# A one-core decoder layer: the first two heads' rows read straight from DRAM in blocks of 16 partitions and split in place, and context products of 512 columns spread over the fill

## The chip, the cores and the metric

One of the eight cores of a Trainium2 chip runs the kernel; the other seven are idle. The metric is the device time of one execution in microseconds (us). The kernel before takes 926.01 us, the median of 3 runs that lie between 922.55 and 927.5 us.

## The reference, cut to what matters

A decoder layer over 2048 rows of 256 columns: self-attention with 16 heads of 16 columns, a normalisation, cross-attention by Fourier correlation with 1601 context rows, a normalisation, an int8 feed-forward product, a normalisation. The change touches the start of the self-attention, and the projection of the context rows.

```python
def attn(inputs, rotation_params, entangle_params):          # inputs [1, 2048, 256]
    x = inputs.reshape(B, T, 16, 16).transpose(0, 2, 1, 3)
    q = x * rotation_params[None, :, None, :]
    k = x * entangle_params[None, :, None, :]
    scores = jnp.einsum('bhid,bhjd->bhij', q, k) / 4.0
    out = jnp.einsum('bhij,bhjd->bhid', softmax(scores), x)
    return out.transpose(0, 2, 1, 3).reshape(B, T, 256)

x = layernorm(x + attn(x, rotation_params, entangle_params))
k = ctx @ Wk + bk;  v = ctx @ Wv + bv                         # ctx [1601, 256]
...
```

## The kernel before, in words

**Precision.** Queries and keys are f32, but TensorE multiplies them as fp32r, which is cheaper and keeps fewer bits. So each query and key row is split into a high part (rounded to fp32r) and a low part (the rest), and the three products that matter are stacked along the contraction: a ring tile of a head holds 16 rows each of (high, low, high) keys against (high, high, low) queries, 48 rows, twice (partitions 0 to 47 and 64 to 111), and two rows more for the maxima of the score rows (`K_PARTS`, `Q_PARTS`, `ROWS`, `KROWS`, `GROUP`).

**Units.** A unit is one block of 128 rows of one head (queries in the first pass, keys in the second) against all 2048 of the other side; there are 16 heads x 16 units. Two passes run over each head. The first, `maxima` (PE, line 405) and `reduce_max` (DVE, line 1006), makes scores of 128 queries x 1024 keys (half a unit, two matmuls of 512 columns) and takes their row maximum out of PSUM; two PSUM slots alternate. The second, `scores` (line 429), `exps` (ACT, line 683) and `values` (line 440), makes scores again with the maximum subtracted by the two extra rows, takes exp, and multiplies by the values. The first pass runs `AHEAD` = 21 units ahead of the second. Those 21 units, 42 half-unit steps, are the **fill**: PE's loop over `step`, DVE's loop over `g` ahead of `stretch`. After it both passes run side by side, unit by unit.

**What sets the order.** Each engine's program is written out by hand and runs in that order; semaphores hold it where it needs another engine. SP issues nearly all DMAs, in the order of `sync`, and an SP instruction that waits holds every DMA behind it.

**How the parts are made, before.** SP loads x transposed (`xT`), first its rows 0 to 127 in two halves. DVE multiplies it by the rotation or entangling parameters (`full_piece`, lines 989 and 992), ACT rounds that to fp32r (`take_high`, line 644), DVE subtracts (line 1001). For head 0, `send_first` copies the 16 rows of the head from these tiles to the six places in each ring tile, SBUF to SBUF, 12 DMAs (line 295). All heads' parts go to DRAM (`send_parts`, lines 309 and 310), and heads 1 to 15 come back from there with `load` (12 DMAs, lines 260 and 263). The parts of x's rows 128 to 255 are made later, the low ones by POOL (line 779).

**Also in the fill.** Weight products that fold the projections (`ab`, lines 369 to 380) run on PE before the first step; `context` (line 395), 52 calls of 256 columns (each call is two f32 passes in the trace), runs after steps 4 to 33, and ACT copies each context tile out of PSUM (line 674). `turn_maxima` transposes head 0's maxima at step 34, DVE copies them (`copy_turned`, line 1022), and SP's `rows` (line 277) writes them into the two extra rows of the query tile; `scores` of the head waits for that (`m_rows`). Then POOL adds the context bias and works on the context's transform between the heads.

The SP program from the first load to the maxima's rows, before:

```python
send_parts(0)
...
sp.wait_ge(parts_out[0], 64)
sp.wait_ge(S("k_ones"), 2)
load(sp, 1, 1)
load(sp, 2, 2)
sp.wait_ge(S("low_late"), 2)
send_parts(1)
rows(sp, 0, 2 * (UNITS + 1) + 1)
sp.wait_ge(parts_out[1], 64)
```

Of the kernel before, what the change touches and what calls it, by code (L numbers as in the profile page):

```python
# [24 lines left out]
P = 128  # L25
# [17 lines left out]
BODY = 6  # L43
LOOPS = 0
# [4 lines left out]
BODY_USES = BODY * (2 * UNITS + 2)  # L49
# [10 lines left out]
LATE_LOADS = 8  # L60


def tables():
# [12 lines left out]
    f = np.float32  # L76
    return {
        "tab_fwd": t1.astype(f), "tab_inv": t2.astype(f),
# [8 lines left out]
def decoder_layer(nc, A, out):  # L87
# [27 lines left out]
    xT = sb(O_Y, [P, CT, L])  # L115
    O_FULL, O_HIGH = (O_SP, O_FR), (O_SP + 16 * KB, O_P)
    full = [[sb(O_FULL[c] + 8 * KB * n, [P, L]) for n in range(2)] for c in range(CT)]
    high_r = [[sb(O_HIGH[c] + 8 * KB * n, [P, L], F32R) for n in range(2)] for c in range(CT)]
    high = [[t[:, :].bitcast(F32) for t in ts] for ts in high_r]
    ctxT = sb(O_T1, [P, CT, LC])  # L120
# [38 lines left out]
    ones_row = small([1, P])  # L159
    mx, negm = small([P, 2, NT, 2]), small([P, NT])  # L160
# [36 lines left out]
    LEFT = (H - LOOPS * BODY) * UNITS  # L197
# [4 lines left out]
    def ex_bank(e, left=False):  # L202

        if left and e >= WIDE_FROM:
            return ps[:, WIDE_RING[(e - WIDE_FROM) % len(WIDE_RING)], :]
        return ps[:, 4 + e % EX_RING, :]

    def ex_before(e):

        bank = lambda n: WIDE_RING[(n - WIDE_FROM) % len(WIDE_RING)] if n >= WIDE_FROM else 4 + n % EX_RING  # L210
        same = [n for n in range(e) if bank(n) == bank(e)]
        return same[-1] if same else None


# [11 lines left out]
    def S(name):  # L226
        if name not in sems:
# [4 lines left out]
    LAST_USES = FILL_USES + 2 + LOOPS * BODY_USES + 2 * LAST_MAX + (LAST_MAX + UNITS - 12) // UNITS + LAST_MAX // UNITS  # L232

    PIECES = [(0, 0, slice(0, HALF)), (1, 0, slice(0, HALF)), (0, 0, slice(HALF, L)), (1, 0, slice(HALF, L)),
              (0, 1, slice(0, L)), (1, 1, slice(0, L))]
# [30 lines left out]
    def mT_uses(it, hb, left=None):  # L266

        before = hb * UNITS + 11
        if left is not None:
            before = min(before, left - AHEAD - 1)  # L270
        return FILL_USES + 2 + it * BODY_USES + 2 * before + 2 * hb + 1
# [9 lines left out]
    def _(sp):  # L281
        for n in range(2):
            sp.dma_start(xT[:, 0, HALF * n:HALF * n + HALF], A["xT"][0:P, HALF * n:HALF * n + HALF])\
              .then_inc(S(f"xT_in{n}"), 16)
        sp.dma_start(weights[:, :, :], A["weights"].rearrange("(g p) n -> p g n", p=P)).then_inc(S("weights_in"), 16)
        sp.dma_start(ctxT[:, :, :], A["ctxT"].rearrange("(c p) t -> p c t", p=P)).then_inc(S("ctx_in"), 16)
        sp.dma_start(xT[:, 1, :], A["xT"][P:2 * P, :]).then_inc(S("xT_in2"), 16)
        x_v = A["x"].rearrange("(n p) c -> p n c", p=P)

        def send_first(ring, parts, m, tile):  # L290

            for r in (0, GROUP):
                for o, part in parts:
                    if part == m:
                        sp.dma_start(ring[0][r + o:r + o + DH, :].bitcast(F32), tile[0:DH, :]).then_inc(S("first_loaded"), 16)  # L295

        sp.wait_ge(S("high_ready"), 3)
        send_first(q_ring, Q_PARTS, 0, high[0][0])
        sp.wait_ge(S("high_ready"), 4)
        sp.wait_ge(S("k_ones_first"), 1)  # L300
        send_first(k_ring, K_PARTS, 0, high[0][1])
        sp.wait_ge(S("low_ready"), 3)
        send_first(q_ring, Q_PARTS, 1, full[0][0])
        sp.wait_ge(S("low_ready"), 4)
        send_first(k_ring, K_PARTS, 1, full[0][1])
# [1146 lines left out]
```

## Time and profile before

| what | us |
|---|---|
| time, median of 3 runs (lowest, highest) | 926.01 (922.55, 927.5) |
| the profiled execution, its own time | 921.48 |
| its span in the profile | 919.9 |
| PE, DVE, ACT, POOL busy | 811.0, 759.2, 613.5, 192.1 |
| first step of the fill starts on PE | 30.06 |
| last step of the fill starts on PE | 88.71 |
| second pass starts (scores, values) | 89.51, 92.97 |

Views of one profiled execution are used. The chain of waits follows the work that ended last back to the start: what stands in it sets the time. The timeline lists each engine's instructions in order, with the idle time before them and what ended it; rows of like instructions are merged (x4). The windows give each engine's busy time in a stretch, TensorE's granted clock (1.00 is 2.4 GHz, 0.50 is 1.2 GHz) and what the DMA engines moved. All tiles are called t there, so an instruction is told by its line. An f32 matmul of the program stands there as two instructions.

### The profile page before, as it was taken

The page shows a single profiled execution, that of the slowest core. Times are in us where ns is not written, and L with a number is a line of the kernel's source. Part 1 is how long each engine was busy: PE and PEld are TensorE (multiplying, and loading weights), DVE is VectorE, ACT ScalarE, POOL GpSimd, SP SyncE. Part 2 cuts the span into 40 slices and gives each one's busy share as a digit, 9 for nine tenths or more (in the row PEclk, how much of TensorE's full clock was granted, in tenths as well). Part 3 has the DMA queues.
Part 4 walks back from the last instruction along what each step waited for, and adds up shares of the span by engine and source line. Part 5 has one row for each costly group of instructions (what it writes and reads, how often), then busy time and mean ns, then how long its engine had stood idle before and what let it go on. Part 6 is the DMA issues. An engine that isn't in the chain of part 4 may idle for free.

```text
span 919.9 us, 12335 instructions
## 1 busy us (share of the span) xinstructions
PE 811.0 (88%) x4631; PEld 349.3 (38%) x4631; DVE 759.2 (83%) x991; ACT 613.5 (67%) x1170; POOL 192.1 (21%) x163
## 2 busy tenths in 40 slices
PE   3698999999999999999999999999999987988022
PEld 2254333333333333333333333333333323865011
DVE  4588798988989898989898989989898721968887
ACT  2033777776877777777777777877777896502065
POOL 2044604092316350000000000000000001602354
PEclk9597999999999999999999999999999998988555
DMA  9994114222241505050505132241500000000002
GB/s 259 298 259 148 62 22 50 37 35 42 30 59 12 71 1 71 2 69 2 69 8 64 26 46 43 30 58 13 71 1 2 2 1 1 1 0 1 0 0 92
DMA packets 16006, 47.36 MB, mean 51 GB/s; under 512 B 4283, under 2 KB 10955, under 8 KB 11467
## 3 DMA queue, kind: packets, MB, share of 16 engines
q1 hardware_dynamic: 15659, 46.51, 26.3%
q8 instruction: 36, 0.59, 0.3%
q14 instruction: 23, 0.19, 0.1%
q10 hardware_dynamic: 288, 0.07, 0.0%
HBM read 33.98 MB, written 10.49 MB: 48 GB/s over the span
## 4 chain that ended last, share of the span: by engine, by line
PE 76%; DVE 14%; ACT 4%; issue 2%; SPq 2%; DMA 1%; POOL 1%; DVEq 0%; ACTq 0%
PE ps L440 28%; PE ps L429 28%; PE ps L405 14%; DVE t L1006 5%; PE ps L395 3%; ACT t L683 2%; DVE t L1283 2%; SPq L295 2%; DVE t L1155 1%; DVE t L1088 1%; ACT t L687 1%; POOL t L779 1%; PE ps L521 1%; DMA t<-t 1%; DVE t L1389 1%
## 5 line engine op out<-in xcount | busy, mean ns | idle before, releaser
L1006 DVE TENSOR_REDUCE t<-ps 128x1 f32<-128x1024 f32 x512 | 605.6, 1220 | 88.2 <-PE ps L405 84.9
L683 ACT ACTIVATE t<-ps 128x512 f32<-128x512 f32 x1024 | 532.3, 602 | 150.6 <-PE ps L429 148.8
L429 PE MATMUL ps<-t,t 50*128 50x512 f32 x1024 | 360.7, 446 | 1.4 <-ACT t L683 0.3
L405 PE MATMUL ps<-t,t 48*128 48x512 f32 x1024 | 304.1, 458 | 24.4 <-DVE t L1006 13.1
L429 PEld LDWEIGHTS ps<-t,t 50*128 50x128 f32 x1024 | 164.5, 186 | 311.0 <-ACT t L683 299.0
L440 PE MATMUL ps<-t,t 128*32 128x512 f32 x2048 | 274.3, 608 | 8.2 <-ACT t L683 8.2
L779 POOL TENSOR_TENSOR t<-t,t 128x256 f32<-128x256 f32 (+5 forms) x53 | 68.6, 1307 | 606.1 <-DVE t L1030 571.3
L405 PEld LDWEIGHTS ps<-t,t 48*128 48x128 f32 x1024 | 124.3, 187 | 60.9 <-DVE t L1006 29.0
L779 POOL TENSOR_TENSOR t<-t 128x512 f32<-128x512 f32 (+4 forms) x52 | 86.9, 1674 | 51.5 <-DVE t L1155 44.4
L440 PEld LDWEIGHTS ps<-t,t 128*32 128x32 f32 x2048 | 40.4, 108 | 77.5 <-ACT t L683 40.7
L620 PE MATMUL ps<-t,t 128*128 128x128 bf16 x32 | 4.1, 310 | 40.7 <-ACT t L756 40.7
L1027 DVE RECIPROCAL t<-ps 128x16 f32<-128x16 f32 x16 | 4.0, 249 | 36.3 <-PE ps L449 36.3
L395 PE MATMUL ps<-t,t 128*128 128x256 f32 (+1 forms) x104 | 32.2, 428 | 0.0
L743 ACT ACTIVATE t<-t,t,t 128x256 f32<-128x256 f32 x14 | 7.4, 585 | 30.0 <-DVE t L1360 30.0
L674 ACT ACTIVATE t<-ps 128x512 f32<-128x512 f32 (+1 forms) x13 | 7.7, 596 | 28.7 <-PE ps L395 28.7
L395 PEld LDWEIGHTS ps<-t,t 128*128 128x128 f32 (+1 forms) x104 | 17.9, 195 | 10.3 <-issue 8.7
L782 POOL TENSOR_SCALAR t<-t 128x512 f32<-128x512 f32 (+2 forms) x13 | 19.5, 1498 | 2.8 <-PE ps L524 1.8
L521 PE MATMUL ps<-t,t 128*128 128x256 f32 x54 | 19.1, 440 | 0.7 <-DVEq L1182 0.7
L620 PEld LDWEIGHTS ps<-t,t 128*128 128x128 bf16 x32 | 3.1, 141 | 42.9 <-issue 28.9
L524 PE MATMUL ps<-t,t 128*128 128x256 f32 x54 | 17.9, 417 | 0.0
L718 ACT ACTIVATE t<-ps 128x512 f32<-128x512 f32 x9 | 5.4, 597 | 16.0 <-PE ps L526 15.8
L369 PE MATMUL ps<-t 128*128 128x256 f32 x16 | 6.0, 553 | 9.8 <-DMA t<-weights 9.8
(184 smaller groups left out, 396.8 us busy)
## 6 DMA issues: line engine op xcount, KB each, us to landing
t<-k_parts SPq DMA_DIRECT2D x90, 128.0 KB, 6.6
t<-q_parts SPq DMA_DIRECT2D x90, 128.0 KB, 8.2
q_parts<-t SPq DMA_DIRECT2D x4, 1024.0 KB, 8.0
k_parts<-t SPq DMA_DIRECT2D x4, 1024.0 KB, 9.3
t<-x SPq DMA_DIRECT2D x4, 512.0 KB, 11.1
layer_out<-t SPq DMA_DIRECT2D x7, 256.0 KB, 2.5
t<-tab_fwd SPq DMA_DIRECT2D x1, 1728.0 KB, 7.3
t<-ctxT SPq DMA_DIRECT2D x1, 1601.0 KB, 11.6
```

Source lines behind the costliest of these rows:

```text
L295: sp.dma_start(ring[0][r + o:r + o + DH, :].bitcast(F32), tile[0:DH, :]).then_inc(S("first_loaded"), 16)
L395: last = pe.matmul(ps[0:m, CTX_BANKS[t % 3], half * D:(half + 1) * D], ctxT[:, c, t * P:t * P + m], ab[:, c, half * D:(half + 1) * D], sta ...
L405: last = pe.matmul(mx_ps[slot][:, n, :], q_ring[b][r, tile * P:(tile + 1) * P], k_ring[b][r, k0:k0 + CHUNK], start=True, stop=True)
L429: pe.matmul(ex_bank(4 * n + c, left), k_ring[b][r, j * P:(j + 1) * P], q_ring[b][r, c * CHUNK:(c + 1) * CHUNK], start=True, stop=True).the ...
L440: last = pe.matmul(o_ps[32 * c:32 * c + 32, :], v_ring[hb % RING][:, j, :], probs[4 * (n % 2) + c][:, :], start=(j == 0), stop=(j == UNITS ...
L521: pe.matmul(re, tab_fwd[:, f, 0, :], yr, start=True, stop=not odd)
L524: last = pe.matmul(im, tab_fwd[:, f, 1, :], yr, start=True, stop=not odd)
L683: act.activation(probs[4 * (n % 2) + r][:, :], ex_bank(4 * n + r, left), ACT.Exp).then_inc(S("probs_ready"), 1)
L779: return pool.tensor_tensor(o, a, b, op)
L782: return pool.tensor_scalar(o, a, by, None, ALU.mult)
L1006: dve.tensor_reduce(mx[:, g // UNITS % 2, g % UNITS, half:half + 1], mx_ps[slot], AX.XY, ALU.max).then_inc(S("mx_free"), 1)
L1283: tt = lambda o, a, b, op: dve.tensor_tensor(o, a, b, op)
```

## The change

- SP loads the 16 rows of head 0, and then of head 1, from `xT` in DRAM six times over, straight into the six blocks of a tile `raws` (12 DMAs of 16 x 1024 for head 0 in two halves, 6 of 16 x 2048 for head 1). Rows 48 to 63 and 112, 113 are set to 1.0 by memsets (DVE, POOL), and the third block of each waits for them.
- A small table `tab_rows` and one matmul for each of the two heads spread the parameters to those rows; DVE makes `coef` from them, four columns of factors for each row.
- For head 0 ACT makes the high part of every row in the ring tile (four pieces of 1024), and DVE subtracts it from the scaled row, in place (`first_low`), with a low or a negated sign by row, so that the ring tile holds (high, low, high) directly. `send_first` and the loads of heads 0 and 1 from DRAM are gone.
- For head 1 ACT makes the high parts (`second_high`, after the first context tile), POOL the rest: two `scaled_twice` and two subtractions of 2048 columns.
- For all other heads ACT scales and rounds in one operation (`take_high`), and POOL makes the low parts in `take_low`: for each half of x's columns two `scaled_twice` and two subtractions of 128 x 2048. DVE's `full_piece` and subtractions are gone. `take_high(1)` stands behind the context copies and ahead of the first exp.
- SP sends the parts of heads 0 to 7 (`send_parts(0)`) when ACT and then POOL have made them, and `rows` for head 0 stands behind that.
- The folding products move into steps 2 to 7 (three calls each); the context products become 26 calls of 512 columns after steps 8 to 36. The first scores are issued after steps 39 and 40 instead of behind the fill.
- The loop constants of an unused rolled form go away, and the instructions of the second pass stay as they are.

Core of the diff:

```diff
+        def raw_rows(h, r, name):
+            for m in range(3):
+                if m == 2:
+                    sp.wait_ge(S("pads_set"), h + 1)
+                    sp.wait_ge(S("pads_set_high"), h + 1)
+                for at in (0, GROUP):
+                    sp.dma_start(raws[at + m * DH:at + m * DH + DH, h, r], A["xT"][h * DH:(h + 1) * DH, r])\
+                      .then_inc(S(name), 16)
+        raw_rows(0, slice(0, HALF), "raw0_in0")
+        raw_rows(0, slice(HALF, L), "raw0_in1")
         sp.dma_start(weights[:, :, :], ...).then_inc(S("weights_in"), 16)
         sp.dma_start(ctxT[:, :, :], ...).then_inc(S("ctx_in"), 16)
+        raw_rows(1, slice(0, L), "raw1_in")
...
         def send_parts(c):
-            for m, tiles in enumerate((high[c], full[c])):
+            sp.wait_ge(S("high_ready"), 2 * c + 2)
+            for m, tiles in enumerate((high[c], low)):
+                if m:
+                    sp.wait_ge(S("low_ready"), 2 * c + 2)
                 sp.dma_start(qs[m, c * P:(c + 1) * P, :], tiles[0][:, :]).then_inc(parts_out[c], 16)
                 sp.dma_start(ks[m, c * P:(c + 1) * P, :], tiles[1][:, :]).then_inc(parts_out[c], 16)
         send_parts(0)
+        rows(sp, 0, 2 * (UNITS + 1) + 1)
+        sp.wait_ge(S("k_ones"), 1)
         sp.wait_ge(parts_out[0], 64)
-        sp.wait_ge(S("k_ones"), 2)
-        load(sp, 1, 1)
         load(sp, 2, 2)
-        sp.wait_ge(S("low_late"), 2)
         send_parts(1)
-        rows(sp, 0, 2 * (UNITS + 1) + 1)
-        sp.wait_ge(parts_out[1], 64)
...
         # tensor
+        for h in range(RAW_HEADS):
+            last = pe.matmul(ps[0:RAW_ROWS, 4, 16 * h:16 * h + 5 * CT], pick[:, h, :], cols[:, :], start=True, stop=True)
...
             if step == 0:
-                pe.wait_ge(S("first_loaded"), 16 * 12)
+                pe.wait_ge(S("first_parts"), 2)
+            elif step == 1:
+                pe.wait_ge(S("first_parts"), 3)
...
+            if 2 <= step < 8:
+                for n in range(3 * (step - 2), 3 * (step - 2) + 3):
+                    fold(n)
-            while step >= FIRST and done < 4 * NCT and done * (2 * UNITS + 2 - FIRST) < (step + 1 - FIRST) * 4 * NCT:
+            while step >= FIRST and done < CT * NCT and done * (2 * AHEAD - 4 - FIRST) < (step + 1 - FIRST) * CT * NCT:
                 context(done)
                 done += 1
+            if step == 2 * AHEAD - 3:
+                pe.wait_ge(S("fold_sb"), 6)
+                pe.wait_ge(S("kv_sb"), NCT)
+                for c in range(EX_RING):
+                    scores(0, c)
+            elif step == 2 * AHEAD - 2:
+                scores(0, 3)
...
         # scalar
+        for n in range(4):
+            r = slice(n // 2 * HALF, n // 2 * HALF + HALF)
+            act.wait_ge(S(f"raw0_in{n // 2}"), 16 * 6)
+            ring, m = ((k_ring, 2), (q_ring, 0))[n % 2]
+            act.activation(ring[0][0:RAW_ROWS, r], raw[0][:, r], ACT.Copy,
+                           scale=coef[0:RAW_ROWS, m, 0:1]).then_inc(S("first_high"), 1)
...
+        take_high(1)
+        act.wait_ge(S("second_parts"), 2)
...
         # gpsimd
+        def scaled_twice(o, a, by):
+            return pool.tensor_scalar(o, a, by, 1.0, ALU.mult, ALU.mult)
+        link(scaled_twice(raw[0], raw[1], coef[0:RAW_ROWS, 3, 1:2]))
+        link(scaled_twice(raw[1], raw[1], coef[0:RAW_ROWS, 1, 1:2]))
+        for ring, t in ((k_ring, raw[0]), (q_ring, raw[1])):
+            o = ring[1][0:RAW_ROWS, :]
+            tt(o, t, o.bitcast(F32), ALU.subtract).then_inc(S("second_parts"), 1)
+        def take_low(c):
+            pool.wait_ge(S(f"xT_in{c}"), 16)
+            pool.wait_ge(S("rotq_ready"), 1)
+            if c:
+                pool.wait_ge(parts_out[c - 1], 64)
+            for kq, by in enumerate((rotq, entc)):
+                link(scaled_twice(low[kq][:, :], xT[:, c, :], by[:, c:c + 1]))
+                pool.wait_ge(S("high_ready"), 2 * c + kq + 1)
+                tt(low[kq][:, :], low[kq][:, :], high[c][kq][:, :], ALU.subtract).then_inc(S("low_ready"), 1)
...
         for h in range(RING):
             take_values(h)
+        take_low(0)
+        take_low(1)
         pool.wait_ge(S("kv_sb"), NCT)
```

Where the instructions now stand. First SP's queue around the rows of head 0's maxima (t_50, t_51 are the high parts, t_54, t_55 the low ones, t_68 the query ring tile of head 0, t_131 the turned maxima); this is the changed kernel:

```order
L319 DMA q_parts<-t_50 128x2048 [waits high_ready]
L320 DMA k_parts<-t_51 128x2048
L319 DMA q_parts<-t_54 128x2048 [waits low_ready]
L320 DMA k_parts<-t_55 128x2048
L288 DMA t_68<-t_131 2x16x128 [waits mx_free]
L288 DMA t_68<-t_131 2x16x128
L273 DMA t_67<-k_parts 16x2048 [waits parts_out0,k_ones]
```

In the kernel before, the rows stood behind `send_parts(1)`, whose low parts were POOL's two subtractions (t_52, t_53, wait `low_late`):

```order
L309 DMA q_parts<-t_56 128x2048 [waits low_late]
L310 DMA k_parts<-t_57 128x2048
L309 DMA q_parts<-t_52 128x2048
L310 DMA k_parts<-t_53 128x2048
L277 DMA t_68<-t_129 2x16x128 [waits mx_free]
L277 DMA t_68<-t_129 2x16x128
L326 DMA t_101<-tab_block 16x384 [waits parts_out1]
```

So `rows` now stands behind a wait for POOL's `take_low(0)`. Second, POOL's program up to those low parts in the changed kernel (t_57 is `raws`, t_66 and t_69 head 1's ring tiles, t_49 `xT`):

```order
L824 TENSOR_SCALAR t_57<-t_57,t_127 114x2048 [waits second_high,first_parts]
L824 TENSOR_SCALAR t_57<-t_57,t_127 114x2048 [waits pool_chain]
L807 TENSOR_TENSOR t_66<-t_57,t_66 114x2048 [waits pool_chain]
L807 TENSOR_TENSOR t_69<-t_57,t_69 114x2048
L850 COPY t_81<-t_64 128x16x16 [waits x_in]
L850 COPY t_82<-t_64 128x16x16
L850 COPY t_83<-t_64 128x16x16
L824 TENSOR_SCALAR t_54<-t_49,t_128 128x2048 [waits rotq_ready,xT_in0]
L807 TENSOR_TENSOR t_54<-t_54,t_50 128x2048 [waits high_ready,pool_chain]
L824 TENSOR_SCALAR t_55<-t_49,t_125 128x2048
L807 TENSOR_TENSOR t_55<-t_55,t_51 128x2048 [waits high_ready,pool_chain]
L824 TENSOR_SCALAR t_54<-t_49,t_128 128x2048 [waits parts_out0,rotq_ready,xT_in1]
```

Before, POOL had only the two subtractions ahead of its context work:

```order
L779 TENSOR_TENSOR t_52<-t_52,t_56 128x2048 [waits high_ready]
L779 TENSOR_TENSOR t_53<-t_53,t_57 128x2048 [waits high_ready]
L803 COPY t_81<-t_64 128x16x16 [waits x_in]
L803 COPY t_82<-t_64 128x16x16
L803 COPY t_83<-t_64 128x16x16
L779 TENSOR_TENSOR t_84<-t_84,t_61 128x512 [waits kv_sb]
```

Four scaled products and two subtractions more now come ahead of the parts' way to DRAM. Third, ACT at the end of the context copies in the changed kernel (t_84 is the context tile, t_52 and t_53 the high parts of x's rows 128 to 255):

```order
L706 ACTIVATE t_84<-ps 65x512 [waits kv_zero,kv_ps]
L676 ACTIVATE t_52<-t_49,t_128 128x2048 [waits rotq_ready,xT_in1]
L676 ACTIVATE t_53<-t_49,t_125 128x2048
L715 ACTIVATE t_71<-ps 128x512 [waits scores_ready,quads_done,second_parts]
L715 ACTIVATE t_72<-ps 128x512 [waits scores_ready]
```

The two operations of `take_high(1)` stood after the third context copy before; now they are the last thing ahead of the first exp.

## Rows read from the trace of the kernel before

**Rows 1.** The page: busy time and its share; share of the chain by engine.

```profile
PE 811.0 (88%) x4631; PEld 349.3 (38%) x4631; DVE 759.2 (83%) x991; ACT 613.5 (67%) x1170; POOL 192.1 (21%) x163
PE 76%; DVE 14%; ACT 4%; issue 2%; SPq 2%; DMA 1%; POOL 1%; DVEq 0%; ACTq 0%
```

**Rows 2.** Windows: us; PE, PEld, DVE, ACT, POOL busy; PEclk, DMA share, GB/s.

```profile
20.00:30.00 10.00, 0.00 (x0) 0.00 (x0) 0.00 (x0) 0.44 (x3) 0.00 (x0) 0.56 0.96 142
52.00:54.00 2.00, 2.00 (x9) 1.12 (x9) 1.54 (x3) 1.64 (x2) 2.00 (x1) 1.00 1.06 189
64.00:66.00 2.00, 2.00 (x10) 0.85 (x9) 1.73 (x2) 0.60 (x1) 0.00 (x0) 1.00 1.01 426
200.00:400.00 200.00, 196.38 (x1198) 77.10 (x1194) 180.00 (x176) 155.58 (x300) 60.00 (x51) 0.99 0.26 36
```

**Rows 3.** The chain in order of time, to the first step: start us, us, what.

```profile
0.85 4.18 DMA t<-cols
...
9.70 0.63 SPq L295
...
24.43 5.58 DMA t<-t
30.06 0.81 PE ps L405 x2
```

**Rows 4.** The same chain, two steps of the fill.

```profile
65.50 0.42 PE ps L405 x2
65.93 1.06 PE ps L395 x4
66.99 0.43 PE ps L405 x2
```

**Rows 5.** The same chain, end of the fill and start of the second pass.

```profile
88.71 0.80 PE ps L405 x2
89.51 0.47 PE ps L429 x2
...
92.97 1.86 PE ps L440 x8
```

**Rows 6.** Timeline, the first 100 us: start, us, engine, line, operation.

```profile
6.72 3.90 ACT L644 ACTIVATE t<-t 128x1024 fp32r<-128x1024 f32 x4 [3.70 <-DVE t L992]
8.59 4.62 DVE L1001 TENSOR_TENSOR t<-t,t 128x1024 f32<-128x1024 f32 x4
9.83 5.96 PE L369 MATMUL ps<-t 128*128 128x256 f32 x16 [9.83 <-DMA t<-weights]
18.80 0.59 ACT L649 ACTIVATE t<-ps 1x512 f32<-1x512 f32 x1 [8.18 <-PE ps L380]
30.90 5.75 DVE L1006 TENSOR_REDUCE t<-ps 128x1 f32<-128x1024 f32 x5 [17.69 <-PE ps L405]
49.45 3.70 ACT L644 ACTIVATE t<-t 128x2048 fp32r<-128x2048 f32 x2
61.36 1.01 SPq L309 DMA_DIRECT2D q_parts<-t  x1
81.20 15.99 POOL L779 TENSOR_TENSOR t<-t,t 128x512 f32<-128x512 f32 x13 [19.71 <-ACT t L674]
98.22 2.06 ACT L683 ACTIVATE t<-ps 128x512 f32<-128x512 f32 x4 [0.53 <-PE ps L429]
```

**Rows 7.** POOL's groups by form: busy us, mean ns of one.

```profile
L782 POOL TENSOR_SCALAR t<-t 128x512 f32<-128x512 f32 x10 | 14.9, 1491 | 0.8
L779 POOL TENSOR_TENSOR t<-t,t 128x2048 f32<-128x2048 f32 x2 | 9.0, 4534 | 6.8 <-ACT t L644 6.8
L803 POOL COPY t<-t 128x256 f32<-128x256 f32 x16 | 6.3, 399 | 0.0
L782 POOL TENSOR_SCALAR t<-t 128x1024 f32<-128x1024 f32 x1 | 2.8, 2792 | 0.1
L841 POOL COPY t<-t 128x512 f32<-128x512 f32 x1 | 0.6, 616 | 0.1
```

More of the change, by code:

```diff
@@ L301, in _ @@
[L301 to L305, printed above, removed]
+        for i in range(4):
+            sp.dma_start(x_sb[:, 4 * i:4 * i + 4, :], x_v[:, 4 * i:4 * i + 4, :]).then_inc(S("x_in"), 16)
         def send_parts(c):
-            for m, tiles in enumerate((high[c], full[c])):
+            sp.wait_ge(S("high_ready"), 2 * c + 2)
+            for m, tiles in enumerate((high[c], low)):
+                if m:
+                    sp.wait_ge(S("low_ready"), 2 * c + 2)
@@ new lines, in _ @@
+        pe.wait_ge(S("v_set"), RING)
+        pe.wait_ge(S("k_ones"), 1)
+        more = lambda n: n < LEFT
+        for c in range(EX_RING):
+            scores(1, c)
+        for n in range(LEFT):
+            h, j, g = n // UNITS, n % UNITS, n + AHEAD
+            late = n > LAST_MAX
+            mx_slot = lambda: 0 if late else use % 2
+            mb = g // UNITS % RING
+            values(n)
+            if more(n + 1):
+                scores(n + 1, 3)
+            if j == 12 and more(n + UNITS):
+                turn_maxima(h + 1, use, mx_slot(), late)
+                use += 1
+            if more(g):
+                if g % UNITS == 0:
+                    pe.wait_ge(kq_loaded[mb], (g // UNITS // RING + (1 if mb >= RAW_HEADS else 0)) * (16 * LOADS))
+                maxima(mb, 0, g % UNITS, use, mx_slot())
+                use += 1
+            if more(n + 2):
+                scores(n + 2, 0)
+                scores(n + 2, 1)
+            if j == 0 and n:
+                turn_out(h - 1, (h + 1) % 2, use, mx_slot(), late)
+                use += 1
+            if more(g):
+                maxima(mb, 1, g % UNITS, use, mx_slot())
+                use += 1
+            if more(n + 2):
+                scores(n + 2, 2)
@@ L687, in copy_out @@
             act.activation(o_sb[bank][:, :], o_ps, ACT.Copy).then_inc(S("o_copied"), 1)
-        def stretch(it, first, last, left=False):
-            for n in range(first, last + 1):
-                hb, j = n // UNITS, n % UNITS
-                for r in range(3):
-                    exps(it, n, r, left)
-                if j == 0 and n:
-                    copy_out(it * BODY + hb - 1, (hb + 1) % 2)
-                exps(it, n, 3, left)
-        stretch(0, 0, 0)
-        stretch(0, 1, LEFT - 1, True)
+        for n in range(LEFT):
+            h, j = n // UNITS, n % UNITS
+            for r in range(3):
+                exps(n, r)
+            if j == 0 and n:
+                copy_out(h - 1, (h + 1) % 2)
+            exps(n, 3)
         copy_out(H - 1, (H - 1) % 2)
@@ L1082, in _ @@
-        use = stretch(0, 0, 0, use)
-        use = stretch(0, 1, LEFT - 1, use, LEFT)
-        normalise((H - 1) % RING, H - 1, (H - 1) % 2, LOOPS * BODY_USES + use, 0)
+        more = lambda n: n < LEFT
+        for n in range(LEFT):
+            h, j, g = n // UNITS, n % UNITS, n + AHEAD
+            late = n > LAST_MAX
+            mx_slot = lambda: 0 if late else use % 2
+            if j == 12 and more(n + UNITS):
+                dve.wait_ge(m_rows[h % RING], h // RING * 32 + 32)
+                copy_turned(use, mx_slot())
+                use += 1
+            for half in range(2):
+                if more(g):
+                    reduce_max(half, g, use, mx_slot())
+                    use += 1
+                if half == 0 and g % UNITS == 0:
+                    if g <= LEFT:
+                        split(g // UNITS - 1)
+                if half == 0 and j == 0 and n:
+                    normalise((h - 1) % RING, h - 1, (h + 1) % 2, use, mx_slot())
+                    use += 1
+            if g % UNITS == UNITS - 1 and more(g):
+                negate(g // UNITS, g // UNITS % 2, use)
+            if n == LEFT - UNITS + 4:
+                dve.wait_ge(S("attn_used"), H - 1 + RING)
+                for t in range(NT):
+                    ins = dve.bn_stats(stats[:, t, 0, :], y_sb[:, t, 0:D - DH])
+                link(ins)
```

334 lines of the change are left out of this document (141 added, 193 removed).

## The prediction

> **What bounds the kernel now.** I read the page first, then the windows by stage, the chain of waits, and the timelines of ACT, POOL and SP. PE is busy for 88% of the span and holds 76% of the chain [rows 1]; from 200 to 400 us it is busy 196.4 of 200 us at full clock [rows 2]. The second pass is bound by PE, and the change leaves its instructions alone, so I look only at when that pass begins. Its scores start at 89.51 and its first values product at 92.97 us [rows 5]; every us by which 92.97 moves is a us of the total. Ahead of it stand 30 us in which the fill cannot start, and 59 us of fill. In the 30 us the chain runs over the parameters (landed at 5.03), the split, then SP's twelve copies of 16 rows, to the first step at 30.06 [rows 3]. PE has nothing to do from 20 to 30 us and its granted clock falls to 0.56, while the DMA engines are busy 96% of the time and move only 142 GB/s [rows 2]. In the fill a step with context work takes 1.49 us, from 65.50 to 66.99, all of it PE [rows 4], against 1.15 us of DVE (5.75 for five reduces) [rows 6].
>
> **First step.** The copies go, and the rows come straight from DRAM. The parameters land at 5.4 instead of 5.0, since one more issue stands ahead (0.4, an estimate below SP's 0.63 [rows 3]). Spreading and coefficients: four small PE instructions, at most 0.37 each as the folds' (5.96 for 16 [rows 6]), and four tiny DVE operations, together 2 us by my estimate, to 7.4. ACT's pieces of 1024 columns take 0.98 each and DVE's 1.16 [rows 6]: high k to 8.4, low k to 9.6, low q to 10.8. The first step starts at 10.8, 19.3 earlier. This needs the first half of head 0's rows by 7.4: 0.39 MB, at the 189 GB/s of the stretch in which such 16-row loads run [rows 2] 2.1 us, after four to six issues, so about 6.2.
>
> The Trainium skill speaks against blocks of 16 partitions: its page "SBUF — State Buffer", section on the DMA port swizzle, says that 16 partitions reach 4 of 16 ports, and measures 104 GB/s. The trace agrees that narrow loads are slow, but less so (189 beside 426 GB/s [rows 2]). By the page's figure each half would take 3.8 us, the second half would come at most 2 us late, and the sum below would be some 915. At the rows' rate the loads hide behind the coefficients, and the measurement decides.
>
> **Steps 0 to 36.** DVE's third piece (to 11.9) and its reduces let step 2 start at 13.2. Folding took 8.9 us, 9.83 to 18.76 [rows 6]; it moves into steps 2 to 7 with six pairs of maxima at 0.4 to 0.8 (4.1 with the changes between kinds): 26.2. The first context product waits for ACT's copies of the fold, 1.7 (three of 512 columns at 0.59 [rows 6]). The context has as many columns as before (52 x 256 = 26 x 512), so a step with one call costs the same 1.49. With the bias row 0.9, one call 1.0, 25 steps at 1.49 (37.3), three steps without a call at 0.5 and the turn, 0.3, step 36 ends at 68.9 and step 39 at **71.3**. There PE wants the first scores. If nothing else held, they would come 18 us early.
>
> **What else they need.** (1) ACT: last context copy 0.6, then `take_high(1)`, 3.7 for two operations of 2048 [rows 6]: it reaches the first exp at 73.6, not before. (2) `rows` of head 0. In SP's queue it now stands behind `send_parts(0)`, and that waits for POOL's low parts. POOL starts head 1 when ACT has made `second_high`: context tile 0 at 31.2, copy 0.6, two operations 3.7, so 35.6. Then come two scaled products, two subtractions at 4.53 [rows 7], three copies (1.1, at 0.4 each) and the same four operations again. With S for one `scaled_twice` of 2048 columns, and 0.7 for the links: 35.6 + 18.2 + 1.1 + 0.7 + 4S = **55.6 + 4S**. Then two 1 MB transfers go out; at 426 GB/s [rows 2] they take 4.9, and the small rows come behind them in the same queue: with start and landing 7.0 (4 if they overtake, 9 if SP's issues cost 1.0 each [rows 6] and the queue is full). So the scores start at 62.6 + 4S, if that is later than 71.3.
>
> **The price of S.** No row shows POOL with two operations and a factor for each partition. Below, POOL's copy, one input and one output like this one, takes 399 ns for 256 and 616 for 512 elements, 0.85 ns each more: 1.9 us for 2048. In the middle, its scaling with one operation takes 1491 for 512 and 2792 for 1024, 2.54 each more: 5.4 [rows 7]. Above, twice that: 10.8, if the second operation costs another pass. Scaling one input is slower there than subtracting two (2.8 for 1024, against 2.3, half of 4.53), so its price is that of a path through the arithmetic, not of the data, and another form need not share it. Between the nearest row by what is moved (1.9) and the nearest by name (5.4) I take **3.2**, their geometric mean.
>
> **The sum.** 55.6 + 12.8 + 7.0 = 75.4 for the scores. Before, values came 3.46 behind the scores [rows 5]; now two pairs of maxima lie between (0.8 each, 88.71 [rows 5]), partly beside exps: 4.9. Values start at 80.3 instead of 92.97, so 12.7 us are saved: 921.48 becomes 908.8 on the profiled execution's own time. That execution lies 4.5 below the median, 926.01; from the median, **913.3, said as 913**.
>
> Costed at nothing: the pads (memsets done before the 16-row loads need them); the loads of x and `xT`, which end near 30, ahead of ACT's and POOL's use; head 1's rows, needed at step 32, near 62, made at 35.6 + 2S + 9.4 = 51.4 (cover gone from S = 8.5, each us of S then costs two more); SP's `load` of head 2, behind the parts near 76, needed 11 units into the second pass, near 109 at 2.6 us a unit (2.06 + 0.53 [rows 6]); POOL's second `take_low`, after which come 16.0 us of context bias [rows 6] and the release of the first normalisation: near 108, needed after 16 units, near 122. DVE loses eight operations of the split; it was not the bound.
>
> **Rivals.**
> *Line rate.* The copy's price holds, S = 1.9: low parts at 63.2, rows at 70.2, hidden behind the fill. ACT's 73.6 then decides, four exps and two scores more bring values to 77.2: 15.8 saved, **910**. For it: the copy row. Against: both scaling rows [rows 7]. The Trainium skill's page "GPSIMD Engine Reference", section "Engine selection", calls one-input work on that engine roughly line rate; the scaling rows here do not bear that out.
> *The single-operation price.* S = 5.4: low parts at 77.2, rows at 84.2, values at 89.1: 3.9 saved, **922**. For it: it is the same operation by name. PE and DVE would stand idle some 13 us at step 39.
> *Slower: SP waits for POOL.* Two operations cost two passes, S = 10.8: low parts at 98.8, rows at 105.8, values at 110.7, 17.7 later than before: **944**. The place is SP's wait for `low_ready` ahead of `rows`; from S = 6.4 on (62.6 + 4S + 4.9 = 92.97) the change loses. Against: POOL's loop would have to be slower than anything it does here.
> *The fill is slower than counted.* If TensorE stays at its lower level (0.50) through the folds and ten context steps, as when it came out of its idle stretch [rows 2], step 39 comes 5 us later, and POOL's start 4: **918**.
>
> **How the numbers follow.** 0.5%, 4.6 us, is about what a measurement can tell from no change. Forecast (S from 2.4 to 4.2, 911 to 918) 0.36; line rate 0.22; single-operation price 0.24, of which 0.08 lies above 4.6 us saved; slower 0.10; slow fill 0.08, mostly still faster. Faster 0.73, same 0.15, slower 0.12. The range, 907.5 to 924, takes in all but the slower case and some of its edge; the forecast alone is 911 to 918.
>
> **What would show it.** Right: PE's first maxima near 11; step 39 near 71; POOL's scaled products of 2048 at 2.4 to 4.2 us; the first exp's wait ended by a DMA of `rows`, values near 80; the second pass at its old 2.6 us a unit. Wrong: scaled products above 6.4; a first step after 14, from late rows; a stall at step 32 for head 1; or a stall within the second pass at the second head's rows, if SP is still held by POOL's second low parts.

## The result, and the profile after

The changed kernel takes **910.67 us** (median of 4 runs, 909.62 to 910.9) beside 924.28 for the kernel before (4 runs, 920.73 to 927.5; 926.01 was the median of the first three): ratio 0.9847, 95% interval 0.9813 to 0.9882, so 11 to 17 us less. In a repeat the ratio was 0.9837 (0.9807 to 0.9867). The profiled execution of after took 910.72 us against 921.48 for that of before: 10.8 us less. Two executions were disturbed and count in no ratio, one of before beside experiments 1 to 4 (3598.8 us) and the first, profiled one of the kernel with eight pieces in experiment 6 (1164.21 us), so that this kernel's first median is 907.7 with it and 906.13 without.

The page, with the rows that answer to [rows 1]:

```profile
span 909.3 us, 12257 instructions
...
PE 807.5 (89%) x4583; PEld 337.4 (37%) x4583; DVE 757.9 (83%) x991; ACT 621.4 (68%) x1174; POOL 223.7 (25%) x174
...
PE 78%; DVE 14%; ACT 4%; issue 2%; POOL 1%; DMA 0%; SPq 0%; DVEq 0%; POOLq 0%; ACTq 0%
```

DMA and SP's queue are down to 0% of the chain (1% and 2% before [rows 1]). Windows of after, columns as in [rows 2]:

```profile
0.70:6.70 6.00, 0.91 (x4) 0.85 (x4) 4.48 (x7) 0.00 (x0) 5.92 (x5) 1.00 0.55 141
26.50:28.50 2.00, 0.68 (x7) 0.32 (x6) 2.00 (x2) 1.64 (x5) 0.00 (x0) 1.00 1.10 348
30.50:33.50 3.00, 3.00 (x5) 0.79 (x4) 1.22 (x1) 0.00 (x0) 0.00 (x0) 0.50 0.20 61
...
66.00:68.00 2.00, 0.41 (x2) 0.14 (x1) 2.00 (x4) 0.00 (x0) 0.00 (x0) 0.96 0.79 328
68.00:74.00 6.00, 5.92 (x10) 1.66 (x10) 2.67 (x4) 0.60 (x1) 1.75 (x1) 0.50 0.78 289
76.00:80.00 4.00, 1.60 (x9) 0.67 (x7) 4.00 (x4) 4.00 (x4) 1.86 (x1) 1.00 1.10 131
82.00:88.00 6.00, 6.00 (x26) 1.99 (x25) 2.69 (x3) 3.38 (x7) 5.92 (x3) 0.50 0.90 229
200.00:400.00 200.00, 196.23 (x1205) 76.95 (x1201) 180.74 (x178) 155.26 (x299) 52.22 (x48) 1.00 0.30 41
```

The second pass is as it was (196.2 of 200 us, 196.4 before [rows 2]). Three times PE idles (26.5 to 28.5, 66 to 68, 76 to 80), and each time it works at 0.50 a little later. The chain of after, to ACT's first work (start us, us, what), to set beside [rows 3]:

```profile
1.39 1.77 DVE t L1031
...
3.18 0.31 SPq L300
...
3.54 3.17 DMA t<-xT
...
6.78 1.28 ACT L662
```

These are the memset of the pads, one of SP's copies of 16 rows, its landing at 6.71, then ACT's load of its table. The timeline of after, by engine (PE, ACT, POOL, DVE, SP):

```profile
11.89 0.80 PE L419 MATMUL ps<-t,t 48*128 48x512 f32 x2 [6.43 <-DVE t L1048]
...
28.57 0.66 PE L404 MATMUL ps<-t,t 1*128 1x512 f32 x1 [1.39 <-ACT t L684]
...
66.99 0.30 PE L426 MATMUL ps<-t,t 128*128 128x128 f32 x1 [0.88 <-DVE t L1067]
68.08 0.79 PE L419 MATMUL ps<-t,t 48*128 48x512 f32 x2 [0.79 <-DVE t L1056]
...
74.16 1.31 PE L409 MATMUL ps<-t,t 128*65 128x512 f32 x2
...
82.59 1.94 PE L451 MATMUL ps<-t,t 128*32 128x512 f32 x8
...
6.78 1.28 ACT L662 ACT_TABLE_LOAD   x1 [6.78 <-DMA t<-xT]
...
76.00 3.88 ACT L676 ACTIVATE t<-t,t 128x2048 fp32r<-128x2048 f32 x2
79.78 3.50 ACT L715 ACTIVATE t<-ps 128x512 f32<-128x512 f32 x7
...
38.34 4.05 POOL L824 TENSOR_SCALAR t<-t,t 114x2048 f32<-114x2048 f32 x2 [29.50 <-ACT t L668]
...
59.05 1.98 POOL L824 TENSOR_SCALAR t<-t,t 128x2048 f32<-128x2048 f32 x1
61.11 4.54 POOL L807 TENSOR_TENSOR t<-t,t 128x2048 f32<-128x2048 f32 x1
...
64.08 0.19 DVE L1061 TENSOR_REDUCE t<-t 128x16 f32<-128x32 f32 x1
64.30 1.38 DVE L1063 CAST t<-t 128x16 fp32r<-128x16 f32 x1
...
68.24 2.02 SPq L288 DMA_DIRECT2D t<-t  x2
```

What to see. The first step starts at 11.89 (30.06 before [rows 3]), the values at 82.59 (92.90 before in this view; 92.97 by the chain [rows 5]). POOL's scaled product of 2048 columns takes 1.98 us, its subtraction 4.54 as before [rows 7]. SP issues the rows at 68.24, and no wait for a DMA ends last ahead of the scores: the first exp (79.78) follows `take_high(1)` on ACT, and that follows the last context product (74.16 + 1.31). So 18 us won at the start are 10.3 at the values; 8 were lost in the fill and behind it. One row is out of line: DVE rounds 16 maxima at 64.30 in 1.38 us. In the trace of before 15 of 16 such roundings take 0.17 or 0.18. This one ends when POOL's subtraction ends (61.11 + 4.54 = 65.65); I call such a wait of a DVE operation for the end of a POOL operation a **hold**. The place is a head's **boundary**, where DVE rounds the head's maxima, subtracts, and PE turns them. PE idles twice behind this hold (0.88 and 0.79 us) and runs at 0.50 from 68 to 74. The second of the two idle stretches belongs to the boundary itself: in nine other profiles of the experiments it is there alone, with 0.64 to 0.79 us, and the 8 us around and behind it are at 1.00.

### The profile page after: what moved, and what is told of

Its sections match the earlier page's. It is cut to its first block, busy times and chain, and to the rows that moved or that the text cites. A ratio compares the mean times of both kernels' runs of the same rounds, so it can differ in the third digit from the quotient of the medians.

```text
span 909.3 us, 12257 instructions
## 1 busy us (share of the span) xinstructions
PE 807.5 (89%) x4583; PEld 337.4 (37%) x4583; DVE 757.9 (83%) x991; ACT 621.4 (68%) x1174; POOL 223.7 (25%) x174
## 4 chain that ended last, share of the span: by engine, by line
PE 78%; DVE 14%; ACT 4%; issue 2%; POOL 1%; DMA 0%; SPq 0%; DVEq 0%; POOLq 0%; ACTq 0%
PE ps L451 28%; PE ps L440 27%; PE ps L419 15%; DVE t L1056 3%; PE ps L409 3%; ACT t L715 2%; DVE t L1329 2%; DVE t L1201 1%; DVE t L1134 1%; ACT t L719 1%; POOL t L807 1%; PE ps L380 1%; DVE t L1435 1%; DVE t L1414 1%; DVE t L1436 1%
## 5 line engine op out<-in xcount | busy, mean ns | idle before, releaser
L419 PE MATMUL ps<-t,t 48*128 48x512 f32 x1024 | 301.0, 453 | 17.0 <-DVE t L1056 10.1
L807 POOL TENSOR_TENSOR t<-t,t 128x256 f32<-128x256 f32 (+6 forms) x57 | 86.8, 1532 | 566.3 <-DVE t L1080 553.5
L409 PE MATMUL ps<-t,t 128*128 128x512 f32 (+1 forms) x52 | 32.5, 709 | 0.0
L824 POOL TENSOR_SCALAR t<-t,t 128x2048 f32<-128x2048 f32 (+1 forms) x6 | 11.9, 1976 | 36.2 <-ACT t L668 29.5
L636 PEld LDWEIGHTS ps<-t,t 128*128 128x128 bf16 x32 | 3.1, 140 | 43.2 <-issue 28.8
L537 PE MATMUL ps<-t,t 128*128 128x256 f32 x54 | 17.6, 410 | 1.4 <-DVEq L1228 1.4
L540 PE MATMUL ps<-t,t 128*128 128x256 f32 x54 | 17.5, 407 | 0.0
L542 PE MATMUL ps<-t,t 128*128 128x256 f32 x42 | 13.0, 391 | 0.0
```

The source lines that it names most:

```text
L409: last = pe.matmul(ps[0:m, CTX_BANKS[t % 3], :], ctxT[:, c, t * P:t * P + m], ab[:, c, :], start=(c == 0), stop=(c == CT - 1))
L419: last = pe.matmul(mx_ps[slot][:, n, :], q_ring[b][r, tile * P:(tile + 1) * P], k_ring[b][r, k0:k0 + CHUNK], start=True, stop=True)
L537: pe.matmul(re, tab_fwd[:, f, 0, :], yr, start=True, stop=not odd)
L540: last = pe.matmul(im, tab_fwd[:, f, 1, :], yr, start=True, stop=not odd)
L542: last = pe.matmul(im, tab_fwd[:, f, 0, :], src[:, SLOT_I[f], cols], start=False, stop=True)
L807: return pool.tensor_tensor(o, a, b, op)
```

## Experiments

All were timed beside the kernel before on the same chip, in three groups (1 to 4; 5 with the first run of the eight pieces; 6); a ratio is to that kernel.

**1. POOL's products in one operation** (a_single).

```diff
-            return pool.tensor_scalar(o, a, by, 1.0, ALU.mult, ALU.mult)
+            return pool.tensor_scalar(o, a, by, None, ALU.mult)
```

> The changed kernel with POOL's six scaled products in one operation (factor per partition) instead of two; the values are the same. Theory 1, the prediction's: the product's price stands four times ahead of the low parts that SP's queue waits for before it sends the rows of head 0's maxima. If one operation costs 5.4 us (the single-operation rows of the kernel before) instead of the 1.98 measured, the low parts end at 65.65 + 4 x 3.4 = 79.3, the rows are issued near 82, the first values product starts near 89 to 91 instead of 82.6, and the time rises by 6 to 9 us, to 917 to 920. Rival A: the factor per partition sets the product's speed, not the number of operations: 1.9 to 2.2 us again, and no change within 2 us. Rival B: the products become slow, but the second pass does not start by these rows: no change within 2 us although they take 5.4.

Measured: 930.31 us, ratio 1.0058 (1.003 to 1.0087). Group by form, then timeline (DVE, POOL), then windows of this kernel:

```profile
L824 POOL TENSOR_SCALAR t<-t,t 128x2048 f32<-128x2048 f32 x4 | 21.8, 5447 | 6.6 <-DMA k_parts<-t 6.6
```

```profile
125.48 6.07 DVE L1063 CAST t<-t 128x16 fp32r<-128x16 f32 x1
...
122.62 8.89 POOL L807 TENSOR_TENSOR t<-t 128x4096 f32<-128x4096 f32 x1 [0.24 <-POOL t L807]
...
90.82 1.93 PE L451 MATMUL ps<-t,t 128*32 128x512 f32 x8
```

```profile
125.00:130.00 5.00, 2.81 (x17) 0.92 (x15) 4.93 (x3) 2.66 (x5) 5.00 (x1) 1.00 0.00 0
130.00:140.00 10.00, 6.52 (x24) 2.98 (x24) 7.38 (x8) 2.94 (x6) 1.52 (x1) 0.50 0.01 3
```

The price by name was right for the form by name: 5.45 us with one operation, 1.98 with two. The values start at 90.82, as the theory had it (89 to 91), but the time, 917 to 920 by the theory, was missed: it is 19.6 longer than the changed kernel's, and the values are only 8.2 later. The rest is at a place that I had not looked at, the second head's boundary: its rounding, issued at 125.48, stands still until POOL's addition ends (122.62 + 8.89 = 131.51), PE runs dry, and then works at 0.50.

**2. The same, and head 0's rows ahead of SP's wait for POOL** (b_single_rows); **3. the rows ahead alone** (c_rows_first). The rows edit, in `send_parts`:

```diff
+                if m and not c:
+                    rows(sp, 0, 2 * (UNITS + 1) + 1)
                 if m:
                     sp.wait_ge(S("low_ready"), 2 * c + 2)
...
         send_parts(0)
-        rows(sp, 0, 2 * (UNITS + 1) + 1)
```

> As the run before it (one operation), and SP sends the rows of head 0's maxima between the high and the low parts, ahead of the wait for POOL. Theory 1: SP's wait is the place, so the slow products no longer matter: values start at 82 to 85, and the time is within 2.5 us of the changed kernel's. Rival: POOL's longer work holds the second pass in another way (head 1's parts, which the first exp waits for, now end near 58; or DVE's operations that stand still beside POOL's): still 5 us or more slower.

> The changed kernel with only the rows of head 0's maxima sent ahead of the wait for POOL's low parts. Theory 1 with the measured product of 1.98 us: the rows were already hidden, and the first exp waits for ACT's two operations behind the last context copy (79.8): rows issued at about 68.3 as before or a little sooner, values within 1 us of 82.6, time the same within 2 us. Rival: the rows still held the first scores, behind 2 MB of low parts: values 2 to 4 us earlier.

Measured: 930.52, ratio 1.006 (1.003 to 1.0091); and 910.59, ratio 0.9856 (0.9774 to 0.9939). With single operations the values start at 85.23, 5.6 earlier than in experiment 1, so at 5.45 a product SP's wait for POOL does hold the second pass, as the theory had it; but the time does not move, as the rival had it. With the change's own products the time does not move either. Both kernels have a hold at the second head's boundary. Experiment 2, then 3 (timeline of DVE, POOL and PE):

```profile
118.03 4.17 DVE L1064 CAST t<-t 128x16 fp32r<-128x16 f32 x1
123.25 7.99 DVE L1068 TENSOR_TENSOR t<-t,t 128x16 f32<-128x16 f32 x1
```

```profile
111.01 3.49 DVE L1064 CAST t<-t 128x16 fp32r<-128x16 f32 x1
...
105.53 8.93 POOL L808 TENSOR_TENSOR t<-t 128x4096 f32<-128x4096 f32 x1 [0.24 <-POOL t L808]
...
79.21 1.93 PE L452 MATMUL ps<-t,t 128*32 128x512 f32 x8
```

In 3 the values started at 79.21, 3.4 ahead of the changed kernel, and the hold at 111 took as much back. The rival on record had the values 2 to 4 us earlier, but the rows are not the reason: the unaltered kernel, run again in experiment 6, started its values at 78.97. What it shares with experiment 3 is a shorter hold at 64 (0.52 us in both). What an earlier start is worth hangs on where the next boundary falls within POOL's work.

**4. Head 0's rows loaded behind weights and context** (i_rows_late): the two `raw_rows(0, ...)` calls moved down two loads.

> The changed kernel with head 0's rows loaded behind the weights and the context (2.7 MB, about 6.3 us at 426 GB/s) instead of ahead of them. Theory: each us by which the first step comes later is a us of the total: first step near 18 instead of 11.9, values near 88 to 89, time 5 to 7 us more. Rival: the fill's length is set elsewhere (weights, context, POOL), and the early first step is worth less than 2 us: time up by under 2.

Measured: 917.19, ratio 0.9901 (0.9866 to 0.9935). First step (timeline):

```profile
18.77 0.80 PE L419 MATMUL ps<-t,t 48*128 48x512 f32 x2 [8.92 <-DVE t L1048]
```

The start comes 6.9 us later. The end comes 6.5 us later by the medians, and 5.0 by the two ratios (0.9901 beside 0.9847), each known to about 3 us. So most of what the first step gains reaches the end; this is shown for 6.9 of its 18.2 us.

**5. Reductions in place of rounding and subtraction** (l_reduces, once more as r_reduces_again), **with rows ahead** (n_rows_reduces), **with single operations** (m_single_reduces).

```diff
-            dve.tensor_reduce(negm[:, :], mx[...], AX.X, ALU.max, negate=True)...
-            dve.tensor_copy(msplit_high, negm[:, :]).then_inc(S("split_chain"), 1)
+            dve.tensor_reduce(pair[:, :, 0], mx[...], AX.X, ALU.max, negate=True)
+            dve.tensor_reduce(pair[:, :, 1].bitcast(F32R), mx[...], AX.X, ALU.max)...
+            dve.tensor_reduce(msplit_high, mx[...], AX.X, ALU.max, negate=True)...
...
-            dve.tensor_tensor(msplit[:, 1, :], negm[:, :], msplit[:, 0, :], ALU.subtract)
+            dve.tensor_reduce(msplit[:, 1, :], pair[:, :, :], AX.X, ALU.add)
```

> The changed kernel with VectorE's rounding of the 16 maxima and the subtraction after it (128x16, L1063 and L1067) written as four reductions, each with one operand in SBUF; the values are the same. Port theory: a rounding copy or a subtraction of two SBUF operands on VectorE stands still while POOL runs a two-operand addition (1.38 us at 64.30 instead of 0.17 here; 6.07 at 125.48 in the kernel with single-operation products; 3.49 at 111.01 in the one with the rows sent first), and a reduction does not (0.19 us in all of them). Then no reduction is longer than 0.3 us, TensorE's 0.88 us at the turn is gone, the clock stays at 1.00 up to about 72, the first values start near 79.3 as with the rows sent first (82.6 now), and nothing is lost at the second head's boundary near 111: 907.4 us, 3.3 less than 910.7. Rival: whatever small work VectorE does at that moment is held, by POOL's traffic as a whole: then a reduction is the one that takes over 1 us, at 64 and at 111, and the time stays within 1 us of 910.7.

> The kernel with head 0's rows sent ahead of SP's wait for POOL's second pair, with the four reductions in place of the rounding copy and the subtraction. Port theory: with the copy, values started at 79.3 and the second head's copy was held 3.49 us at 111.01, at a cost of 3.3 us of TensorE's time between 110 and 120, and so the total stayed at 910.6; with reductions the early start is kept: 907.3 us, no reduction over 0.3 us. Rival: the 3.3 us were lost elsewhere, in the clock or the transfers after the start: 910.6 within 1 us.

> POOL's products in one operation (5.44 us each), with the four reductions. The kernel with single operations alone took 930.3 us; its first values start at 90.8 against 82.6, which is 8.2 of the 19.6 us that it is slower. Port theory: the rest is the second head's rounding copy, held for 6.07 us at 125.48 behind POOL's addition of 128x4096, and the half clock that follows (0.50 to 0.64 from 130 to 145); with reductions that goes, the low parts still end near 79.5 and values start near 90.8, and the time is about 919 us (917 to 921). Rival: the later loss comes from POOL's chain itself (the bias additions end at 122 instead of 105, and the first normalisation waits for them): then about 930 us, with TensorE idle after 125 still.

Measured: 906.12, ratio 0.9814 (0.9788 to 0.984); 906.17, 0.9822 (0.9797 to 0.9846); and 918.89, 0.9955 (0.9933 to 0.9976). The port theory gave 907.4, 907.3 and 919; its rivals 910.7, 910.6 and 930. The plainest rows are those of the last kernel (timeline, DVE and POOL):

```profile
123.80 0.18 DVE L1063 TENSOR_REDUCE t<-t 128x16 fp32r<-128x32 f32 x1
125.12 0.18 DVE L1068 TENSOR_REDUCE t<-t 128x16 f32<-128x32 f32 x1
...
123.85 8.94 POOL L808 TENSOR_TENSOR t<-t 128x4096 f32<-128x4096 f32 x1 [0.24 <-POOL t L808]
```

The reduction at 125.12, of the same size, lies in the middle of the addition and takes 0.18 us: of these small operations only the rounding copy and the subtraction of two SBUF operands are held. The last kernel's values start at 92.21, later than in experiment 1 (90.82), and its time is 11.4 us shorter, so what experiment 1 lost behind its values was the hold and what followed it. The Trainium skill's page "SBUF — State Buffer", section "Who interferes with whom", has this rule: VectorE and GpSimd share one pair of SBUF ports under an exclusive lock, which a cast can need and a subtraction of two SBUF inputs needs against a GpSimd operation that reads SBUF, a reduction never. The rows agree: 1.38, 3.49, 4.17, 6.07 and 7.99 us held, each to the end of a POOL operation, and 0.17 to 0.19 for all these reductions in every profile that has them. One hold does not fit; it stands in the last section.

**6. The changed kernel again, and three beside it on one chip** (q_changed_again, r_reduces_again, g_ctx256, s_pieces_again).

> The changed kernel itself, unaltered, beside the next three on one chip, so that differences of half a per cent can be read. Its ratio to the kernel before was 0.9847 (0.9813 to 0.9882). Port theory: it stays the slowest of this group but the one with products of 256 columns, 2 to 4 us above the kernel with reductions. Rival (the earlier differences came from one chip against another): all within 1 us.

> The four reductions in place of VectorE's rounding copy and subtraction, beside the changed kernel on the same chip. Port theory: 3.3 us less than the changed kernel by the start of the first values (79 against 82.6), so about 0.9965 of its time; rival: within 1 us of it.

Measured: 909.37 (908.17 to 910.68) and 906.76 (904.15 to 907.77); ratios 0.9837 (0.9807 to 0.9867) and 0.9803 (0.9775 to 0.9831). The reductions win 2.6 us, and the two kernels' runs do not overlap; the theory had them win it by an earlier start, but their values start at 80.62, later than the changed kernel's. In this execution of the changed kernel the rounding at 64 was held for 0.52, not 1.38, the clock stayed at 1.00 from 66 to 72, and values began at 78.97. It lost at the fourth head's boundary. Changed kernel, repeat (timeline of DVE, PE and POOL, then a window), and last the same window of r_reduces_again:

```profile
64.48 0.52 DVE L1063 CAST t<-t 128x16 fp32r<-128x16 f32 x1
78.97 1.93 PE L451 MATMUL ps<-t,t 128*32 128x512 f32 x8
...
197.14 1.13 DVE L1063 CAST t<-t 128x16 fp32r<-128x16 f32 x1
...
192.90 5.34 POOL L807 TENSOR_TENSOR t<-t 128x512 f32<-128x512 f32 x4
```

```profile
201.00:209.00 8.00, 8.00 (x39) 3.48 (x35) 5.08 (x5) 4.46 (x9) 0.00 (x0) 0.58 0.01 4
```

```profile
201.00:209.00 8.00, 8.00 (x57) 3.10 (x49) 7.44 (x8) 6.24 (x13) 0.00 (x0) 1.00 0.01 4
```

The rounding takes 1.13 us, held to the end of POOL's additions (198.24); PE idles 0.81 behind it, and 8 us at a mean clock of 0.58 follow: the head took 46.5 us from normalisation to normalisation where others take 43.1. The first profile of the changed kernel had 44.1 there (rounding 1.16), the kernel before 45.4 (1.21), the kernels with reductions 43.1 to 43.2. So this hold is older than the change.

**Context products of 256 columns** (g_ctx256): 52 calls instead of 26 over the same steps, which is 104 instructions instead of 52 in the trace.

> The changed kernel with its 52 context products of 512 columns cut to 104 of 256, in the same steps of the fill. Theory (columns set the price): one of 512 takes 0.69 us by its record and one of 256 took 0.43 before, with its successor behind it, so a step with a product lasts 1.49 us as now and the time is within 1 us of the changed kernel. Rival (each product has a price of its own, its load of weights): 52 more of them at 0.06 to 0.17 us, the gap between 2 x 0.43 and 0.69 being the upper end, make the fill 3 to 9 us longer.

Measured: 910.8 (909.06 to 914.3), ratio 0.9852 (0.9822 to 0.9881). The chain, changed kernel and this one:

```profile
52.34 0.43 PE ps L419 x2
52.77 1.06 PE ps L409 x2
53.83 0.42 PE ps L419 x2
```

```profile
52.27 0.43 PE ps L419 x2
52.70 1.06 PE ps L409 x4
53.77 0.43 PE ps L419 x2
```

1.06 us both ways, in a step of 1.49 as before [rows 4]: columns set the price. The time is 1.4 us above the repeat's, a little outside the 1 us on record, and the runs of the two kernels overlap.

**ACT's last high parts in eight pieces** behind the exps of units 1 to 8, on top of rows ahead and reductions, with POOL's second low parts and the two table loads moved behind (o_rows_red_pieces, again as s_pieces_again).

```diff
-        take_high(1)
...
             exps(n, 3)
+            if 1 <= n <= 8:
+                high_piece(n - 1)
```

> The rows sent first and the four reductions, and ACT's 3.88 us of high parts for the second eight heads' channels cut in eight pieces behind the exponentials of units 1 to 8, POOL's second low parts and the two table loads moved behind it. Theory: the first exponential then waits for its scores alone, about 1.2 us earlier, and ACT has room (2.0 of 2.6 us per unit, 0.5 more for eight units): 906.1 us against 907.3. Rival: the pieces make exponentials late, or POOL's later chain holds the first normalisation: no gain or up to 3 us slower than the same kernel without pieces.

> Rows sent first, four reductions, and ACT's high parts for the second channels in eight pieces behind the exponentials of units 1 to 8: once more, since its first profile was of a disturbed execution; the first median of its times, 907.7, was 1.5 us above the kernel without pieces. Theory: the first exponential starts as soon as its scores are there, 2 to 3 us ahead of 76.2, and something after it gives that back (an exponential that waits for a piece, or the first normalisation for POOL's later chain), which this profile is to show: 906 to 908. Rival: nothing is given back, and the time is 904.

Measured: first 906.13 (ratio 0.9823, 0.9793 to 0.9852), which is the 906.1 on record and level with the 906.17 of the same kernel without pieces, not 1.5 us above it as the second expectation took it. Again, on the chip of the changed kernel's repeat, **904.72** (904.23 to 905.86), ratio 0.9787 (0.9757 to 0.9816). Timeline (ACT, PE) and a window of the second run:

```profile
74.20 2.06 ACT L725 ACTIVATE t<-ps 128x512 f32<-128x512 f32 x4 [1.97 <-PE ps L443]
...
77.04 1.93 PE L454 MATMUL ps<-t,t 128*32 128x512 f32 x8
```

```profile
90.00:100.00 10.00, 10.00 (x64) 3.75 (x56) 8.99 (x9) 10.00 (x20) 7.17 (x3) 1.00 0.00 0
```

The first exp waits for its scores alone, and ACT, full while it makes the pieces, never holds PE. The second run came near the rival's 904. It is the fastest of all: 4.7 us below the changed kernel beside it. The pieces' own share is not shown: the kernel with reductions alone beside it (906.76, 904.15 to 907.77) lies 2.0 higher by medians, lacks the rows ahead too, and has runs within its range; and in the group before, the pieces made no difference.

## Why the prediction was right, step by step

| step | predicted | measured |
|---|---|---|
| first step of the fill | 10.8 | 11.89 |
| last fold and its maxima end | 26.2 | 27.18 |
| one scaled product of 2048 (S) | 3.2 | 1.98 |
| POOL starts head 1; low parts end | 35.6; 68.4 | 38.34; 65.65 |
| last context product ends | 68.9 | 75.5 |
| ACT reaches the first exp | 73.6 | 79.78 |
| first scores; first values | 75.4; 80.3 | 77.56; 82.59 |
| profiled execution's own time | 908.8 | 910.72 |

**The sum** came out right (913 against 910.67, well within the range), and that is luck in part. Its steps erred both ways: S was too dear, 1.22 us four times or 4.9, while the end of the context products was set 6.6 too early and ACT's arrival 6.2. At the values 2.3 us of error were left. From profile to profile the change saved 10.8 us, where the sum had 12.7.

**What bounds** was right: the second pass is untouched, and an early start goes over into the time, 5.0 to 6.5 of 6.9 us in experiment 4. It holds only where the next boundaries do not fall into POOL's work (experiment 3).

**First step.** It came 1.1 late. ACT's table load, 1.28 us, stands behind the wait for the rows; the sum had none. The pads, costed at nothing, are on the chain too: their memset ends at 3.16, and the copy that landed last is issued at 3.18. That copy landed at 6.71, where I had 6.2. The second half held nobody: ACT's four pieces run from 8.07 to 12.34 without a gap. The Trainium skill's "SBUF — State Buffer", section on the DMA port swizzle, by whose 104 GB/s I estimated that half up to 2 us late, measures one transfer to 16 partitions; here several copies to different blocks run at once, and the DMA engines moved 141 GB/s from 0.7 to 6.7 us in all, so no run here tests the page's figure.

**S** was the step that failed by size: 1.98, the copy's price and the line-rate rival's, not the mean of copy and single operation. The Trainium skill's page "GPSIMD Engine Reference", section "Engine selection", calls one-input work roughly line rate; that held for the form with two operations, and experiment 1 shows that it does not for the form with one. With it fell the forecast's mechanism: the low parts ended at 65.65, SP issued `rows` at 68.24, and step 39 came only at 77.2, so the scores did not wait for `rows`, and the fill and ACT set the start. Experiment 3 moved `rows` ahead and won nothing. At 5.45 a product the mechanism is there (experiment 2 beside 1: values 5.6 earlier).

**The fill.** 1.49 us a step was exact. But step 36 ended 6.6 late: 1.0 from the start and the folds, 1.7 for a half-clock stretch after the wait for ACT's fold copies (30.3 to 33.7), 1.7 of idling at the boundary (0.88 and 0.79, the second also there without a long hold), and 3.0 for the three steps at 0.50 after it; that is 7.4, so the rest of the fill was 0.8 shorter than counted. The slow-fill rival had nearly the size of the clock's share (5 against 4.7) and put it into the folds and ten context steps; here it came in two pieces, each after an idle stretch of PE. The hold of DVE by POOL stood nowhere in the prediction: it took DVE as "not the bound" and POOL's work as a matter of POOL's time alone.

**The rivals.** Line rate gave the right time (910) with values at 77.2; they came 5.4 later, for the reasons above; in the repeat, with the shorter hold, they came at 78.97, 1.8 later. The single-operation price and the slower case fell with S. Experiment 1 built the former: values at 90.8 (the rival had 89.1) but 930 instead of 922, since it too left out the hold; with reductions in place of the held operations the time was 918.89 (experiment 5).

**Costed at nothing:** the loads of head 1 and 2, x and `xT`, and POOL's second low parts held nobody in the changed kernel; in experiment 3 the additions behind those low parts held the second head's rounding. Of the signs named, the first maxima and the second pass came. S lay below its 2.4 to 4.2, the first exp's wait was ended by ACT's own queue and not by `rows`, and step 39 came at 77.2, not 71.

**Open.** The median of before over its groups runs from 921.6 to 925.8, so how much of the 13.6 us by medians beyond the profile's 10.8 is real stays open. The rounding at 64 was held 1.38 us in one execution and 0.52 in the next because POOL's subtraction ended at 65.65 in the one and at 64.96 in the other; POOL had started head 1 at 38.34 and 37.66, and why it differed was not tried. The folds within the steps, the scores issued ahead of the fill's end and head 1's rows from DRAM were not tried apart. Why 0.88 and 0.79 us of idling were followed by the lower clock, and 0.64 to 0.79 alone were not, is not shown.

## What to carry to other kernels

When work moves to POOL, look at what VectorE does at that moment, not only at POOL's time: a copy or a two-operand subtraction of 16 columns can cost a head boundary, while a reduction passes. Read the rows of the smallest operations by their longest, not by their mean. And look at the clock behind a short idle stretch of PE: here the stretch at 0.50 cost 3.0 us where the idling cost 1.7, in one of the ten profiles with so little idling at that place.

## What the runs showed of the hardware that was not expected

- The same scaling of 128 x 2048 f32 on POOL, with a factor for each partition, takes 1.98 us when a second operation (times 1.0) follows and 5.45 without it.
- VectorE's rounding of 128 x 16 took from 0.17 to 6.07 us and its subtraction from 0.16 to 7.99, by what POOL was doing. A POOL product of one tensor in SBUF by a factor for each partition holds the rounding too: in experiment 2 the rounding issued at 64.16 took 0.61, to the end of such a product.
- In experiment 1 a subtraction of VectorE issued at 70.60 ended at 73.24, in the middle of a POOL product (69.49 to 74.94): not every hold ends with the operation that seems to cause it, and this one is unexplained.
